# Attention values written by head, half B's transposes among the split pairs, and down weights issued ahead of staging, in a pre-norm attention and feed-forward layer

**Trace summary.** The page is one execution under the profiler, slowest core; times in us unless marked ns, Lnnn a source line. Parts: engine busy times, 40 slices in busy tenths (PEclk is TensorE's granted clock), DMA queues, the critical chain, the costliest instruction groups (busy, mean ns, idle before and its releaser), DMA issues.

```text
span 1707.0 us, 28017 instructions; the slowest of 8 cores (1695.4 to 1707.0 us)
## 1 busy us (share of the span) xinstructions
PE 1675.6 (98%) x9262; PEld 805.9 (47%) x9262; DVE 1088.8 (64%) x1672; ACT 502.1 (29%) x776; POOL 204.3 (12%) x281
## 2 busy tenths in 40 slices
PE   6899999999999999999999999999999999999998
PEld 3388644444444444444444444444444444444443
DVE  4277566388675465335367778557777745787774
ACT  3155566523453111000122223122222211222211
POOL 1133444310100101001000000110000111000021
PEclk9999999999999999999999999999999999999999
DMA  9975778776756646445422226862223686222286
GB/s 297 167 240 180 207 239 255 230 241 204 257 172 235 197 152 198 156 150 191 166 99 74 99 75 194 241 231 85 89 93 106 184 245 213 75 99 74 87 256 225
DMA packets 96442, 297.76 MB, mean 174 GB/s; under 512 B 19888, under 2 KB 20144, under 8 KB 94384
## 3 DMA queue, kind: packets, MB, share of 16 engines
q1 hardware_dynamic: 79312, 236.20, 44.6%
q0 software_dynamic: 16992, 59.78, 10.6%
HBM read 247.71 MB, written 37.75 MB: 167 GB/s over the span
## 4 chain that ended last, share of the span: by engine, by line
PE 91%; DMA 3%; DVE 3%; issue 1%; ACT 1%; SPq 0%; DVEq 0%; POOL 0%; ACTq 0%; POOLq 0%
PE pd L770 29%; PE pd L822 17%; PE lg L822 14%; PE po L822 10%; PE pm L822 7%; PE pd L757 4%; PE pd L698 2%; PE lg L698 2%; DMA ws<-wd 1%; PE po L698 1%; PE pm L698 1%; DMA ws<-wq 1%; PE pd L786 1%; PE pd L640 1%; DVE tcb L1158 1%
## 5 line engine op out<-in xcount | busy, mean ns | idle before, releaser
L770 PE MATMUL pd<-act,ws 128*128 128x512 bf16 (+1 forms) x2048 | 451.5, 379 | 0.6 <-DVE act L1162 0.2
L770 PEld LDWEIGHTS pd<-act,ws 128*128 128x128 bf16 (+1 forms) x2048 | 198.6, 98 | 236.1 <-issue 1.2
L616 POOL DMA_DIRECT2D acc<-stg x64 | 34.6, 542 | 570.5 <-DVE stg L1352 502.5
L757 PE MATMUL pd<-ws,act 128*128 128x512 bf16 (+1 forms) x448 | 99.0, 379 | 1.4 <-ACT vtk L1006 1.4
L822 PE MATMUL po<-act,ws 128*128 128x512 f16 x384 | 90.7, 379 | 0.0
L822 PE MATMUL pm<-act,ws 128*128 128x512 f16 x384 | 90.7, 379 | 0.0
L822 PE MATMUL pd<-act,sw 128*128 128x512 f16 x384 | 90.7, 379 | 0.0
L822 PE MATMUL pd<-actt,ws 128*128 128x512 f16 x384 | 90.7, 379 | 0.0
L822 PE MATMUL lg<-actt,ws 128*128 128x512 f16 x384 | 90.7, 379 | 0.0
L770 PE MATMUL pd<-hid,ws 128*128 128x512 bf16 x384 | 83.7, 379 | 0.0
L1442 DVE TENSOR_TENSOR hid<-gs,pd 128x512 bf16<-128x512 f32 x32 | 21.8, 685 | 93.7 <-PE pd L770 93.6
(11 more groups left out here) (263 smaller groups left out, 2744.9 us busy)
## 6 DMA issues: line engine op xcount, KB each, us to landing
ws<-wg SPq DMA_DIRECT2D x80, 512.0 KB, 3.9
ws<-wu SPq DMA_DIRECT2D x80, 512.0 KB, 4.1
ws<-wd SPq DMA_DIRECT2D x80, 512.0 KB, 5.3
ws<-wv SPq DMA_DIRECT2D x48, 512.0 KB, 5.7
stg<-acc SPq DMA_DIRECT2D x96, 256.0 KB, 7.1
ws<-wq SPq DMA_DIRECT2D x32, 512.0 KB, 6.2
ws<-wk SPq DMA_DIRECT2D x32, 512.0 KB, 5.0
ws<-wo SPq DMA_DIRECT2D x32, 512.0 KB, 5.5
```

Of the source, the lines that this page charges most:

```text
L616: e.dma_start(dst, stg[STG_SLOT[t]][:, :]).then_inc(st_out[STG_SLOT[t]], 16)
L757: ins = e.matmul(bank[:, :], lhs[:, tok:tok + 128], rhs[:, 512 * (c % 4):512 * (c % 4 + 1)], start=(c == 0), stop=(c == NCH - 1))
L770: ins = e.matmul(bank[:, :], lhs[:, 128 * c:128 * (c + 1)], rhs, start=(c == 0), stop=(c == NCH - 1))
```

**Old kernel.**

| | before |
|---|---|
| median of 3 runs | 1706.96 us (1705.32 to 1708.83) |
| the profiled execution, time of the slowest core | 1708.36 us |
| span of its slowest core, core 6 | 1707.0 us |
| spans of the 8 cores | 1695.4 to 1707.0 us |
| PE busy | 1675.6 us (98%) |
| DVE busy | 1088.8 us (64%) |
| ACT busy | 502.1 us (29%) |
| POOL busy | 204.3 us (12%) |

**Task.**

```python
# per token: 16 heads of 128; attention is among the heads of one token
x = layernorm(x)
q, k = split(x @ Wq.T) * SCALE, split(x @ Wk.T)      # each 2*16 half-heads of 64
v = (x @ Wv.T)                                       # 16 heads of 128
att = softmax(q k^T)                                 # 32 x 32 for each token
diff = att[:16, :16] - lam * att[16:, 16:]           # 16 x 16 for each token
out = diff @ v                                       # 16 x 128 for each token
out = out * rsqrt(mean(out * out) + EPS) * (1 - LAM_INIT)
x = x0 + out @ Wo.T + bo
h = silu(layernorm(x) @ w_gate) * (layernorm(x) @ w_up)
x = x + keep_2_of_4(h) @ w_down
```

**Change tried.** Values: each `values` matmul writes its 128 columns to PSUM by head and then token (16 runs of 8 columns, 32 apart) and reads its moving operand `bd` in the same order, where it wrote 128 columns in a row by token and then head. `att_apply` reads both PSUM and `rso` in that order.

Transposes of half B's blocks 4 to 7: ahead of tiles 29, 33, 41 and 51, where they were ahead of tiles 16, 24, 36 and 52. The normalisation of blocks 6 and 7 and the loads of their input go some blocks later.

Schedule: the steps of attention 9 to 16 start at other blocks, the parts of the steps and the chunks of the second norm are at other offsets.

Staging: the four staging loads of the second and third of each eight down pairs are issued behind the next pair's weights rather than ahead of them, as the condition in the diff says.

```diff
--- before.py
+++ after.py
@@ -53,7 +53,7 @@
 NB = len(BLOCKS)
 
 AT_O, AT_G = AT["o", 0, 0], AT["g", 0, 0]
-BASE = ([AT["q", 1, 0] + 2 + 4 * u for u in range(8)] + [AT_O + o for o in (-1, 4, 10, 20, 27, 33, 41, 49)])
+BASE = ([AT["q", 1, 0] + 2 + 4 * u for u in range(8)] + [AT_O + o for o in (-1, 5, 11, 18, 26, 34, 43, 51)])
 KD_AT = [b - 5 for b in BASE]
 KD_AT[8] = AT["k", 1, 15] + 1
 V4_AT = [b - 1 for b in BASE]
@@ -64,12 +64,12 @@
 IN_SPLIT = [n + k for n, hf in DSPLIT.items() for k in range(1, TOGETHER[hf])]
 
 PART_NAMES = ("shift", "exp", "weights", "values0", "values1", "meansq0", "meansq1", "apply0", "apply1")
-STEP_AT = [(0, 0, 1, 4, 6, 5, 7, 5, 7)] * 8 + [(0, 1, 2, 5, 8, 6, 10, 7, 11), (0, 2, 3, 6, 9, 7, 11, 8, 12), (0, 2, 3, 6, 7, 7, 11, 9, 13), (0, 2, 4, 8, 10, 9, 11, 10, 14), (0, 1, 3, 5, 9, 7, 11, 8, 12), (0, 2, 3, 6, 9, 8, 11, 8, 12), (0, 2, 3, 6, 10, 7, 11, 6, 11), (0, 3, 3, 6, 8, 7, 11, 8, 12)]
+STEP_AT = [(0, 0, 1, 4, 6, 6, 7, 5, 6)] * 8 + [(0, 1, 1, 5, 7, 6, 9, 7, 11), (0, 2, 2, 5, 7, 6, 9, 7, 10), (0, 1, 2, 6, 8, 9, 12, 10, 12), (0, 3, 5, 8, 10, 10, 11, 11, 12), (0, 2, 4, 6, 9, 8, 11, 8, 12), (0, 2, 3, 6, 9, 8, 11, 9, 12), (0, 0, 2, 5, 6, 6, 9, 5, 9), (0, 2, 1, 4, 7, 5, 9, 7, 11)]
 
 STEPS_BEFORE_LN2 = (11, 16)
 
-LN2_CHUNKS = {0: {2: range(0, 16)}, 1: {2: range(0, 3), 3: range(3, 6), 4: range(6, 9), 5: range(9, 12),
-                                       6: range(12, 14), 7: range(14, 16)}}
+LN2_CHUNKS = {0: {2: range(0, 15), 6: range(15, 16)},
+              1: {2: range(0, 3), 3: range(3, 7), 4: range(7, 10), 5: range(10, 13), 7: range(13, 16)}}
 
 ACT_SUMS_AT = {AT["d", 1, 3 + 2 * k]: k for k in range(4)}
 FIRST_SUMS_AT = NB - 3
@@ -113,9 +113,10 @@
 
 FIRST_T_AT = {8 + k: k for k in range(4)}
 XRES_AT = (3, 6, 9, 12)
-LN1_PIECES = {4: (5, 5, 7, 7), 5: (12, 12, 14, 14), 6: (16, 20, 24, 26), 7: (30, 34, 38, 42)}
-LN1_RSTD = {4: 6, 5: 13, 6: 22, 7: 36}
-LN1_LOAD = {6: 8, 7: 17}
+LN1_PIECES = {4: (5, 5, 7, 7), 5: (12, 12, 14, 14), 6: (18, 22, 28, 30), 7: (32, 34, 38, 42)}
+LN1_RSTD = {4: 6, 5: 13, 6: 24, 7: 36}
+LN1_LOAD = {6: 14, 7: 20}
+TRANSPOSE_AFTER = {4: 21, 5: 25, 6: 33, 7: 43}
 K_STAGED = 12
 LAID_A = NCH + K_STAGED
 
@@ -164,7 +165,7 @@
 TILES = weight_tiles()
 VB_TILES = [w for w, (k, i, first, last) in enumerate(TILES) if k == "v" and BLOCKS[first][1] == 1 and i % 4 < 3]
 W0 = len(TILES)
-TRANSPOSE_AT = {b: next(w for w in range(8, W0) if TILES[w - 8][3] >= LN1_PIECES[b][3] + 2) for b in range(4, 8)}
+TRANSPOSE_AT = {b: next(w for w in range(8, W0) if TILES[w - 8][3] >= TRANSPOSE_AFTER[b]) for b in range(4, 8)}
 TILE_OF = {}
 for _w, (_k, _i, _first, _last) in enumerate(TILES):
     for _n in range(_first, _last + 1):
@@ -526,8 +527,13 @@
                     e.dma_start(stg[slot][:, :], acc_d[di % 8][:, 512 * (t % 4):512 * (t % 4 + 1)]
                                 ).then_inc(st_in[slot], 16)
 
+            def masks_before_stage(n):
+
+                return n >= 0 and PAIRS[n][0] == "d" and NTH[PAIRS[n]] % 8 in (1, 2)
+
             for n in range(NP):
-                stage_loads(n - 2)
+                if not masks_before_stage(n - 2):
+                    stage_loads(n - 2)
                 kind, q, x = PAIRS[n]
                 for k in range(2):
                     w = W0 + 2 * n + k
@@ -538,6 +544,8 @@
                     tile = 16 * q + (x + 8 * k if kind == "d" else 2 * x + k)
                     dst = p_weights(n, k)[:, :]
                     e.dma_start(dst, w_dram[kind][tile]).then_inc(w_in[w % NSLOT], 16)
+                if masks_before_stage(n - 2):
+                    stage_loads(n - 2)
             for n in (NP, NP + 1):
                 stage_loads(n - 2)
             for t in range(92, 96):
@@ -678,8 +686,10 @@
                 if u >= 1:
                     e.wait_ge(a_ap, 2 * u + k - 1)
                 for g in range(4 * k, 4 * k + 4):
-                    ins = e.matmul(po[k][:, 128 * (g % 4):128 * (g % 4 + 1)], v4[u % 2][:, 128 * g:128 * (g + 1)],
-                                   bd[u % 2][:, 128 * g:128 * (g + 1)], start=True, stop=True)
+                    by_head = po[k][:, :].rearrange("p (h t) -> p h t", h=H)[:, :, 8 * (g % 4):8 * (g % 4 + 1)]
+                    ins = e.matmul(by_head, v4[u % 2][:, 128 * g:128 * (g + 1)],
+                                   bd[u % 2][:, 128 * g:128 * (g + 1)].rearrange("p (t h) -> p h t", h=H),
+                                   start=True, stop=True)
                 ins.then_inc(a_pv, 1)
 
             def mean_square(u, k):
@@ -1200,8 +1210,8 @@
                 t0 = 64 * (u % 8) + 32 * k
                 e.wait_ge(a_rs, 2 * u + k + 1)
                 e.tensor_tensor(act[u // 8][:, :].rearrange("p (h t) -> p h t", h=H)[:, :, t0:t0 + 32],
-                                po[k][:, :].rearrange("p (t h) -> p h t", h=H),
-                                rso[:, :].rearrange("p (t h) -> p h t", h=H), ALU.mult).then_inc(a_ap, 1)
+                                po[k][:, :].rearrange("p (h t) -> p h t", h=H),
+                                rso[:, :].rearrange("p (h t) -> p h t", h=H), ALU.mult).then_inc(a_ap, 1)
 
             def first_act_sum(k):
```

**Predicted.** TensorE, busy for 98% of the span, was taken to bound the kernel. Sum: 1707.0 - 6.3 (wait) - 2.5 (clock) + 1 (strided access) + 0.5 (small new wait) = 1699.7, so 1700 us, range 1693 to 1707.

**After the run.** New time over old: 1.0087, so slower.

The change makes the kernel slower. After it the median of six runs is 1722.64 us, beside 1709.47 us for six of the kernel before; the ratio is 1.0087, 95% interval [1.0071, 1.0103], about 15 us. Ratios, and ranges given in place of a median, leave out executions in which one die ran slower at a lower clock; medians do not. In the profiled executions the eight spans went from 1695.4 to 1707.0 us (before) to 1717.0 to 1719.4 us (after): the slowest core lost 12.4 us, and core 3, which never waited for wq tiles, lost 20.8 us (1696.2 to 1717.0 us).

The account below looks back on a forecast made before the run.

Parts of the forecast that it names:

- the strided read and write: On the 128 values matmuls on TensorE, 12.4 us in all: 1 us added as the likely case; no row prices them.
- the strongest way to slower: Strided operand doubles the values matmuls (+12 us) and transposes stall the pairs by 5 us: about 1714 us; slower 0.13.
- The rival: The strongest way to slower: values matmuls doubled (+12 us), pairs stalled by 5 us, about 1714 us; slower 0.13.
- The wait for the wq tiles: Before the first pair on the slowest core: tiles issue near 63 us, not 70.31 us, taking off 6.3 us.
- a clock of 0.90: Core 6, 60 to 94 us: about a tenth of 26 us lost to the clock; about 2.5 us taken off.
- the two terms: Core 6, 60 to 94 us: 6.3 us off for the wq wait and about 2.5 us off for the clock.
- The gain from it: On the slowest core: gain expected to stop where undisturbed cores end, 1696 us, at about 8 us.
- the order of down weights and staging loads: Down weights ahead of staging: said to touch a stage without idle time; no term in the sum.
- VectorE's apply: Values by head shorten it from 1014 ns, perhaps to 700 ns; no wait of TensorE hangs on it.
- Two transposes four tiles apart: In the strongest way to slower: they hold the queue 13 to 19 us each and stall the pairs by 5 us.

**Why the prediction was wrong.**

I forecast 1700 us and faster; the kernel took 1722.6 us, 0.87% slower than before.

**The main cause.** The values matmuls read their moving operand `bd` by head and then token, so that each bf16 element lies 32 bytes from the last. On the bounding engine their busy time went from 12.4 to 34.8 us, from 0.39 to 1.09 us for each four. With values and apply put back and all else changed, the kernel took 1701.2 us beside 1722.6 us. With the strided read kept and PSUM written in a row it took 1722.0 us, with the strided write kept and the read in a row 1700.0 us (one execution), and the values matmuls were busy for 34.8 and 12.4 us. It is the read alone.

**The step that failed.** I priced the strided read and write at 1 us as the likely case, with no row to go by, and left +12 us to the strongest way to slower. The term measured 22.4 us, beyond even that. The profile showed TensorE busy for 98% of the span, so nearly all that is added to a matmul comes on top; a term with no row and no bound deserved a wide range and a real chance of slower, not 1 us and a chance of 0.13. The rival named the right mechanism (the strided operand slows the values matmuls) and sized it at about half; its other half, transposes that stall the pairs by 5 us, did not come. No matmul of the kernel before reads its moving operand one element at a time at a stride (the nearest, the logits, read runs of 16), so its profile could not price it.

**What the Trainium skill says of it.** The Trainium skill, Advanced Engine Details and Errata, section SBUF Cachelines, says that accesses in the same 16-byte line run at full rate, that at least two hits on a line are needed to absorb the latency, and that a new line at every access is penalised. With one element to a line the matmuls took 34.8 us for 12.4 us, which agrees. With two adjacent elements before each jump of 32 bytes they took 20.1 us: two hits to a line cost less than one, but here they were not enough to absorb it all. Its section PSUM Cachelines says that any non-contiguous access pattern significantly slows matmuls, and that every two consecutive elements should be contiguous. Here a PSUM write in runs of 8 fp32 columns, 32 columns apart, which keeps the second sentence and not the first, left them at 12.4 us; so against the first the measurement decides.

**The wait for the wq tiles.** These are the first weights of the q projection. I said that the first transpose, which held the weight queue for 18.72 us, made core 6 wait 6.3 us for the first q tiles and lose some 2.5 us to a clock of 0.90. That wait is gone on all eight cores after the change; the first wq tiles go out at 63.67 us, where I said near 63 us; the clock of that stretch is 1.00, and the two affected groups of pair matmuls take 16.6 us each where they took 17.8 and 18.1 us, 2.7 us less. So the two terms came as forecast, on the core for which they were worked out. The reason was only part of it: before the change core 4 issued its first q tiles at 62.83 us, as early as any core does after it, and still waited 2.2 us, while core 5 issued them at 66.12 us and did not wait. On the three waiting cores the first tiles took 13.5 to 17.5 us to land, after the change 3.9 to 7.9 us on all eight. Half B's first transpose and a 1 MB input load were in flight beside them, and the change moves both.

**The gain from it.** I expected about 8 us; the change without its values part gave 6.4 us (1701.2 beside 1707.6 us). I credited it to the transposes alone, and that was wrong in its reason: with only the transposes and the input loads beside them moved, the kernel took 1706.4 us, ratio 0.9994 [0.9982, 1.0005]. The wait for q tiles was gone and other waits stood in its place: 3.8 us for half B's v tiles and 2.4 us for down tiles on one core, 4.0 us for down tiles on another. I had written off the order of down weights and staging loads as a change in a stage without idle time, having read that stage's idle time on core 6 (0.4 us for a down tile) and not on the others; cores 2 and 4 of the kernel before waited 3.1 and 3.2 us there.

**The other terms.** VectorE's apply fell from 1014 to 689 ns, as forecast (about 700), and brought nothing that shows, as forecast: with the strided write and the short apply the kernel took 1700.0 us in one execution, with the old layout and the long apply 1701.2 us. Two transposes four tiles apart did not stall the pairs: away from their old place they held the queue for 3.7 to 8.9 and 3.3 to 8.7 us on the eight cores, where they had taken 7.2 to 18.7 and 6.7 to 13.1 us, and no wait for q or k tiles shows on any core.

**What stays open.** It is open how much of the gain is due to the shifted schedule and how much to the down weights ahead of staging; the two were not run apart, nor without the moved transposes. It is open, too, whether it was the transposes or the input load that made the first q tiles land late. Why the same transposes are shorter at their later place is only argued: at the old place they shared the queues with the first loads (DMA share 1.12 on core 6 in that stretch, 0.74 after).

**What to carry to other kernels.**

Before moving a stride from VectorE to a matmul's operands, ask which engine bounds the stage: here 10.3 us of VectorE's time, which had idle time to spare, was bought with 22.4 us of TensorE's. The write to PSUM could be by head for nothing; it was the moving operand's read that cost, in single elements and still in pairs. A layout that is wanted in PSUM would be had cheapest where the write alone is strided, if the moving operand can be laid out in that order by the instruction that produces it (not tried here).

When one core's wait is cleared, look at the same stage and the later ones on all cores before crediting the gain: weight loads that are late in one place can be late in the next, and then the slowest core's time does not move. And when a transfer is late, read its time from issue to landing beside its time of issue: here the issue time alone did not tell which cores would wait.

**What the runs showed of the hardware.**

- A moving operand of 128 bf16 columns read with each element 32 bytes from the last: 1.09 us for four matmuls against 0.39 us in a row. With pairs of adjacent elements, 0.63 us.
- A matmul's output in 16 runs of 8 fp32 columns, 32 apart, in a PSUM bank: 0.39 us for four, the same as in a row.
- The apply on VectorE (512 fp32 from PSUM times 512 fp32 from SBUF, to bf16) took 1014 ns with both inputs read element by element 16 apart, and 689 ns with both read in a row; the place of each output value is the same.
- One DMA transpose of a 128x2048 bf16 block held SyncE's queue for 18.72 us when issued at 51.48 us and for 3.63 us at 127.61 us in the kernel before (core 6), and for 6.36 us at 97.07 us in the one after (core 0). The first transpose alone ranged from 7.2 to 18.7 us over the eight cores of one execution.
- The first 512 KB wq tiles took 13.4 to 17.5 us to land (medians) on the four cores where a DMA transpose issued ahead of them had still 9 to 13 us to land and a 1 MB load 7 to 11 us, and 5.5 to 7.3 us on the four where the transpose had 3 to 5 us and the load at most about 1 us. With both moved behind the first tiles they took 3.9 to 7.9 us.
